# Order and size of the helper work in a recurrence with a router behind it: key copies ahead of fewer, larger spreads

## The chip, the core and the metric

The kernel runs on one core of a Trainium2 chip. The metric is the device time of one execution in microseconds (us), everywhere below; smaller is better. TensorE does matrix products into PSUM, VectorE, ScalarE and GpSimd (POOL in the rows) do elementwise work, SyncE (SP) issues most transfers.

## The reference, cut to what matters

```
x = x + attn(cond(x, cond_1024))            # 2 sequences of 1024 tokens, 256 channels, fp32
  # cond: shared expert + 2 of 8 experts for each token
  # attn: shift mixes, projections r, k, v, rate w; then, per head of 64 channels, along the sequence
  #   y_t = r_t (S + u k_t v_t^T);  S = diag(w_t) S + k_t v_t^T
  #   y is normed per head, scaled, shifted, multiplied with W_o
x = x + ffn(gelu(cond_1024 W_proj + b) W_u + x W_e)
  # ffn: logits of 16 experts, softmax, the best two;
  #   each: relu(h W1 + b1) W2 + b2, weighted with its probability
```

The change lies in the recurrence of `attn` and in the choice of two experts of 16 for `ffn`, with the lists of tokens for each expert's slots.

## The kernel before, in words

Constants, the first router, the shared expert and the slots of 8 experts come first, then `mix_and_project`; they end at 360 us and are not touched. At 702 us the slots of the second 16 experts begin (`expert_slots`, 47 slots of 128 tokens, then the sums); they are not touched either. Between them stands `recurrence`, which the change edits.

`recurrence` works on 16 tiles of 128 tokens (NT), in the order n = 0 to 15: 8 chunks of the sequence (j = n // 2) for 2 batches (b = n % 2). Within a chunk the products of pairs of tokens come from 7 levels (LEVELS): at level l a block of 2^l tokens meets the block before it. For each chunk

- `masks` (TensorE, L1152) and `factors` (ScalarE, L1326) make decay factors by exp: `wkv_left` for keys on odd n, `wkv_right` for r on even n, four of each, two PSUM buffers, one chunk or two ahead;
- `left_keys` (VectorE, L1478) writes the keys of six levels (`wkv_kq`), `right_rows` (L1492) those of r (`wkv_rd`);
- `put_apart` (ScalarE, L1336 and L1342) spreads them over `wkv_rp`, where the two heads of a half stand apart and zeros between them. It is called at the end of an even tile, for the chunk whose first product comes one tile later, and before `keys`.

For each tile, `weigh` (TensorE, L1172) forms 16 products in four units into `wkv_pa`, `choose` (VectorE, L1511) and `choose_wide` (ScalarE, L1353) pick their halves into `wkv_A`, `outputs` (TensorE, L1221 to L1233) forms y and the keys' sum for the state. The last needs `wkv_kt`, the turned keys copied by ScalarE in `keys` (L1385). `moments` (VectorE) adds y, advances the state, and takes mean and variance; POOL makes the inverse root in 12 small steps (`inverse_root`, L1439 to L1443); `normed` (ScalarE, L1379) writes `wkv_yn`; TensorE turns it and multiplies with W_o (`turn_yn`, `project`), `residual` adds to `x_tok`; then `turn_x` (L1195), `x_columns` (ScalarE, L1370), `hidden` (L1201 the hidden row, L1203 the logits), and `tokens` (VectorE, L1579) writes the row `wkv_hl` which SyncE stores. Each engine has its instructions in the order in which the loops `for n in range(FIRST, NT)` write them; semaphores alone tie the engines. There is no scheduler: what is written is the order.

Behind the loop stands the router (VectorE: `choose_experts`, `places`, `row_marks`, `slots_of_experts`, `slots_of_tokens`, `lists`; TensorE: `ranks`, `table`), in three batches of 12, 2 and 2 tiles. Its lists tell POOL which tokens to gather for slot 0 (L629).

## Time and profile before

| | us |
|---|---|
| median of 3 runs | 1075.52 (1074.93 to 1078.7) |
| profiled execution | 1081.19 |
| its span | 1079.5 |
| TensorE (PE) busy | 886.9 (82%) |
| VectorE (DVE) busy | 412.0 (38%) |
| ScalarE (ACT) busy | 312.1 (29%) |
| GpSimd (POOL) busy | 252.3 (23%) |

The execution that was profiled took 1.7 us more than its span. The busy shares are means over all stages; slots of experts with TensorE at nine tenths and the recurrence with less stand beside each other in them. Rows below are either instructions in order of time (start, duration, engine, line, what is written from what, shapes, count; in brackets the idle time of the engine ahead of it and who ended it), groups of them, waits, or pieces of the chain that ended last. An fp32 product is two passes on TensorE, so the count of products in rows of the trace is twice that of the program.

### The profile page before, as it was taken

Reading aid. Unit: us, or ns where it says so; the run is one execution under the profiler, and the core shown is the slowest. Engines: PE = TensorE matmul, PEld = TensorE weight load, DVE = VectorE, ACT = ScalarE, POOL = GpSimd, SP = SyncE. Lnnn points to the kernel's source line nnn. Section 1 sums busy time; section 2 is a strip of 40 time slices with the busy share of each in tenths; the row PEclk is TensorE's granted clock in tenths of the full one; section 3 lists DMA queues with packets and bytes.
Section 4 is the critical chain, followed back from the end, with each engine's and each line's share of the span. In section 5 each row is a group of like instructions: output and inputs, shape, how many; then the busy total and the mean of one; then the engine's idle time right before and its main releaser. Section 6 shows DMA issues by size and latency. Waiting matters only on the chain.

```text
span 1079.5 us, 15230 instructions
## 1 busy us (share of the span) xinstructions
PE 886.9 (82%) x4811; PEld 715.2 (66%) x4811; DVE 412.0 (38%) x1231; ACT 312.1 (29%) x855; POOL 252.3 (23%) x480
## 2 busy tenths in 40 slices
PE   6499999934999777787977785269999999999991
PEld 6356589822444446566766674269999999999990
DVE  0533234327674635655765447701111111111115
ACT  2011022200222444655445421012332332332230
POOL 1177012255200001212212211022222222222210
PEclk9999989966789978889988765579999999999996
DMA  8350079942100200000000000279999999999957
GB/s 270 115 200 34 0 247 347 356 135 78 39 1 0 60 0 2 0 6 11 11 5 11 11 11 10 103 283 346 346 337 336 345 341 339 356 342 339 344 193 243
DMA packets 76109, 176.83 MB, mean 164 GB/s; under 512 B 17967, under 2 KB 46978, under 8 KB 64034
## 3 DMA queue, kind: packets, MB, share of 16 engines
q1 hardware_dynamic: 64146, 148.38, 38.6%
q0 software_dynamic: 9744, 25.84, 6.7%
q10 hardware_dynamic: 2176, 2.10, 0.6%
q8 instruction: 19, 0.31, 0.1%
q14 instruction: 24, 0.20, 0.1%
HBM read 151.51 MB, written 24.77 MB: 163 GB/s over the span
## 4 chain that ended last, share of the span: by engine, by line
PE 42%; DVE 12%; ACT 6%; DMA 4%; issue 3%; POOL 1%; DVEq 0%; POOLq 0%; SPq 0%; ACTq 0%
PE b_yp L533 14%; PE b_hp L524 14%; ACT wkv_rp L1342 3%; PE wkv_pm L1152 3%; PE wkv_pa L1172 3%; DMA b_xr<-tokens,b_token 3%; DVE wkv_A L1511 2%; PE wkv_pk L1233 1%; PE wkv_pf L1201 1%; PE b_tp L513 1%; DVE wkv_state L1526 1%; PE wkv_py L1225 1%; DVE wkv_left L1622 1%; DVE wkv_stats L1551 1%; DVE wkv_rp L1676 1%
## 5 line engine op out<-in xcount | busy, mean ns | idle before, releaser
L524 PEld LDWEIGHTS b_hp<-b_xT,b_wa 128*128 128x128 f32 x1504 | 177.3, 194 | 4.1 <-issue 1.8
L524 PE MATMUL b_hp<-b_xT,b_wa 128*128 128x128 f32 x1504 | 177.8, 277 | 1.2 <-DVE b_xT L574 1.2
L563 ACT ACTIVATE b_hT<-b_hp,b_ba 128x128 f32<-128x128 f32 x376 | 102.3, 383 | 247.2 <-PE b_hp L524 247.2
L533 PE MATMUL b_yp<-b_wb,b_hT 128*128 128x256 f32 x752 | 169.9, 379 | 0.0
L533 PEld LDWEIGHTS b_yp<-b_wb,b_hT 128*128 128x128 f32 x752 | 139.3, 190 | 17.0
L623 POOL DMA_INDIRECT picked<-b_yo,b_dest x47 | 46.9, 997 | 249.5 <-DVE b_token L593 222.7
L1511 DVE COPY_PREDICATED wkv_A<-pick,wkv_pa 128x256 f32<-128x256 int32 x80 | 44.0, 550 | 103.0 <-PE wkv_pa L1172 101.4
L574 DVE COPY b_xT<-b_tp 128x256 f32<-128x256 f32 x47 | 20.0, 425 | 162.6 <-PE b_tp L513 162.6
L583 DVE TENSOR_TENSOR b_yo<-b_yp,b_bb 128x256 f32<-128x256 f32 x47 | 20.0, 425 | 146.7 <-PE b_yp L533 146.7
L1439 POOL TENSOR_TENSOR wkv_newton<-wkv_seed 128x4 f32<-128x4 f32 x48 | 14.3, 298 | 232.2 <-DVE wkv_seed L1562 229.7
L1152 PE MATMUL wkv_pm<-span,rate 128*128 128x512 f32 x128 | 65.0, 639 | 3.8 <-ACT wkv_left L1326 2.3
L1172 PEld LDWEIGHTS wkv_pa<-wkv_rp,wkv_kq 128*128 128x128 f32 x384 | 57.3, 229 | 8.4 <-issue 5.7
L1172 PE MATMUL wkv_pa<-wkv_rp,wkv_kq 128*128 128x128 f32 x384 | 59.4, 313 | 1.3 <-DVE wkv_A L1511 1.3
L629 POOL DMA_INDIRECT b_xr<-tokens,b_token x47 | 45.5, 968 | 56.2 <-DVE b_token L593 42.2
L524 PEld LDWEIGHTS a_hp<-a_xT,a_wa 128*128 128x128 f32 x312 | 41.1, 198 | 10.8 <-DMA a_wb<-in_W2e 3.9
L524 PE MATMUL a_hp<-a_xT,a_wa 128*128 128x128 f32 x312 | 44.0, 286 | 4.3 <-DMA a_wb<-in_W2e 2.9
L616 POOL DMA_DIRECT2D outs<-a_yo x39 | 21.2, 544 | 98.5 <-DVE a_yo L581 98.5
L201 POOL DMA_INDIRECT rows<-x_tok,a_row x32 | 31.3, 977 | 52.3 <-POOLq L309 42.9
L1152 PEld LDWEIGHTS wkv_pm<-span,rate 128*128 128x128 f32 x128 | 23.6, 207 | 27.0 <-issue 16.5
L533 PE MATMUL a_yp<-a_wb,a_hT 128*128 128x256 f32 x156 | 40.9, 386 | 0.0
L1342 ACT ACTIVATE wkv_rp<-wkv_rd 64x256 f32<-64x256 f32 x96 | 39.8, 414 | 1.1
L248 PE MATMUL hp<-xT,w 128*128 x64 | 32.0, 624 | 9.0 <-DVEq L273 9.0
(281 smaller groups left out, 1310.0 us busy)
## 6 DMA issues: line engine op xcount, KB each, us to landing
b_wa<-in_W SPq DMA_DIRECT2D x47, 1024.0 KB
...
```

Source lines behind the costliest of these rows:

```text
L201: pool.indirect_dma_start(d["rows1"], bass.IndirectOffsetOnAxis(t["a_row"][:, k, tt:tt + 1], 0), t["x_tok"][:, tt, :], None).then_inc(rows ...
L248: last = nc.tensor.matmul(o[:, c % 2, :], w[:, k, c * P:(c + 1) * P], t["xT"][:, k, bass.ds(g * (GT * P), GT * P)], start=(k == 0), stop=( ...
L524: last = nc.tensor.matmul(hp[b % 2][:, c // 4, c % 4, :], wa[b][:, k, c * P:(c + 1) * P], xT[b][:, k, :], start=(k == 0), stop=(k == KC - 1))
L533: last = nc.tensor.matmul(yp[b % 2][:, 0:D], hT[b][:, c, :], wb[b][:, c, :], start=(c == 0), stop=(c == C - 1))
L563: last = nc.scalar.activation(hT[b][:, c, :], hp[b % 2][:, c // 4, c % 4, :], ACT.Relu, bias=ba[b][:, c:c + 1])
L616: pool.dma_start(outs[bass.ds(s, 1), :, :].rearrange("s p c -> (s p) c"), yo[b][:]).then_inc(stored[b], 16)
L623: pool.indirect_dma_start(outs, bass.IndirectOffsetOnAxis(dest[b][:, 0:1], 0), yo[b][:], None).then_inc(stored[b], 16)
L629: pool.indirect_dma_start(xr[b][:], None, d["tokens2"], bass.IndirectOffsetOnAxis(token[b][:, 0:1], 0)).then_inc(rows_in[b], 16)
L1152: nc.tensor.matmul(pm[s % 2][:], rate[:, B * c + b, kk * P:(kk + 1) * P], span[:, side, :], start=True, stop=True).then_inc(masks_done, 1)
L1172: last = nc.tensor.matmul(pa[u % 2][:, place_l, c * CH:(c + 1) * CH], keys, rp[l][par][:, c * B + b].rearrange("p h n -> p (h n)"), start= ...
L1342: last = nc.scalar.activation(rp[l][par][hs, :, h, :], rd[l][hs].rearrange("p (q n) -> p q n", q=Q), ACT.Copy)
L1511: ins = nc.vector.copy_predicated(A[b][:].rearrange("p h (n s m) -> p h n s m", s=2, m=m)[:, :, :, 1, :], pick[:, l, :].bitcast(I32).rearr ...
```

## The change

The edits are these.

1. `put_apart` in two parts: part 0 (levels 0 to 3) behind `keys` on even n, part 1 (levels 4 to 6) at the start of the next odd n, ahead of `normed`. `wkv_rd` and `wkv_rp` become one tensor each, so that three levels are one activation of 64 x 768 elements. TensorE waits for part 0 at unit 0 and for part 1 at unit 2. For chunk 0 the parts stand ahead of the right factors and behind them.
2. `tokens(n - 4)` stands first in VectorE's tile, ahead of `choose`.
3. Zeros: VectorE writes the half for even chunks, POOL that for odd chunks.
4. `hidden` multiplies the logits first; in the tail `late_row` waits for them alone.
5. Behind the loop: the running counts `cum` on VectorE (L1599) are gone; TensorE adds them in `ranks` by products with ones, one for each tile, and VectorE writes one sum for each batch. The choices are split and mixed with the last tiles' work; the ranks of batch 0 stand behind the last output projection.
6. The row marks of batch 0 (24 comparisons on VectorE, L1622) become 24 Abs and 24 Relu on ScalarE; the table is in two halves, one for each choice.

```diff
-        def put_apart(c):
+        def put_apart(c, part):
...
-            if c >= 2:
-                act.wait_ge(weights_done, 4 * (2 * c - 2))
+            if part == 0:
+                act.wait_ge(consts, 1)
+                act.wait_ge(right_ready, c + 1)
+                if c >= 2:
+                    act.wait_ge(weights_done, 4 * (2 * c - 2))
...
+            some = slice(1, 4) if part == 0 else slice(4, LEVELS)
             for h in range(2):
                 hs = slice(HD * h, HD * h + HD)
...
-                    last = nc.scalar.activation(rp[l][par][hs, :, h, :], rd[l][hs].rearrange("p (q n) -> p q n", q=Q), ACT.Copy)
+                last = nc.scalar.activation(rp[par][hs, some, :, h, :],
+                                            rd[hs, some.start - 1:some.stop - 1].rearrange("p l (q n) -> p l q n", q=Q), ACT.Copy)
             last.then_inc(spread_ready, 1)
...
+            if n % 2:
+                put_apart((n + 1) // 2, 1)
             if n >= 2:
                 normed(n - 2)
...
-            if n % 2 == 0:
-                put_apart(n // 2 + 1)
             if n >= 0:
                 keys(n)
+                if n % 2 == 0:
+                    put_apart(n // 2 + 1, 0)
...
+        def row_marks(lo, hi):
+            act.wait_ge(places_ready, 1)
+            for kk in range(2):
+                for n in range(lo, hi):
+                    last = nc.scalar.activation(gap[:, kk, n, :], t["row_no"][:], ACT.Abs, bias=away[:, kk, n:n + 1])
+            last.then_inc(gaps_ready, 1)
+            act.wait_ge(gaps_ready, 1)
+            for kk in range(2):
+                for n in range(lo, hi):
+                    last = nc.scalar.activation(in_row[:, kk * NT + n, :], gap[:, kk, n, :], ACT.Relu,
+                                                scale=t["minus_token"][:, n:n + 1], bias=t["token_no"][:, n:n + 1])
+            last.then_inc(marks_ready, 1)
...
     def on_gpsimd(pool):
         steps = [0]
+        for l in range(1, LEVELS):
+            nc.gpsimd.memset(half(kq[l][1][:], 1 << l, 1), 0.0)
+        nc.gpsimd.memset(rp[1][:], 0.0)
...
+            if n >= 4:
+                tokens(n - 4)
             choose(n + 1, 0)
             choose(n + 1, 1)
             if n >= 1:
                 moments(n - 1)
-            if n >= 4:
-                tokens(n - 4)
...
-        choose_experts(0)
-        dve.wait_ge(h_done, NT - 2)
-        router_row(NT - 3)
+        choose_expert(0, 0)
+        late_row(NT - 3)
         tokens(NT - 3)
+        choose_expert(0, 1)
+        late_row(NT - 2)
+        tokens(NT - 2)
+        count_experts(0)
+        residual(NT - 1)
+        for kk in range(2):
+            choose_expert(1, kk)
+        count_experts(1)
         places(0)
-        residual(NT - 1)
-        row_marks(0)
...
+        late_row(NT - 1)
+        for kk in range(2):
+            choose_expert(2, kk)
+        count_experts(2)
         tokens(NT - 1)
-        choose_experts(1)
-        choose_experts(2)
         places(1)
         row_marks(1)
         slots_of_experts()
```

ScalarE at the end of an even tile and the start of the next, before (`wkv_rp` is what is spread, `wkv_kt` the turned keys, `wkv_yn` the normed y):

```order
L1336 ACTIVATE wkv_rp_1<-r_all 64x4x64 x2
L1342 ACTIVATE wkv_rp_1<-wkv_rd 64x4x64 x12
L1385 ACTIVATE wkv_kt<-wkv_pk 128x256
L1379 ACTIVATE wkv_yn<-wkv_y_1,wkv_off,wkv_inv 128x64 x4
L1326 ACTIVATE wkv_left<-wkv_pm 128x512 x2
```

The same place now:

```order
L1420 ACTIVATE wkv_kt<-wkv_pk 128x256
L1358 ACTIVATE wkv_rp<-r_all 64x4x64 x2
L1363 ACTIVATE wkv_rp<-wkv_rd 64x12x64 x4
L1401 ACTIVATE wkv_yn<-wkv_y_1,wkv_off,wkv_inv 128x64 x4
L1345 ACTIVATE wkv_left<-wkv_pm 128x512 x2
```

The copy of the keys has moved past the spreads, which are 6 instructions now and were 14; `wkv_yn` still stands behind all of them.

VectorE in an even tile, from the last work of the tile ahead (`x_tok`) to the pick of unit 2, before, without the small steps between statistics and seed:

```order
L1567 TENSOR_TENSOR x_tok<-x_tok,wkv_pz 128x256
L1511 COPY_PREDICATED wkv_A<-pick,wkv_pa 128x256
...
L1562 TENSOR_SCALAR wkv_seed<-wkv_seed 128x4
L1579 TENSOR_TENSOR wkv_hl<-wkv_pf,wkv_u_row 128x256
L1511 COPY_PREDICATED wkv_A<-pick,wkv_pa 128x16x16
L1567 TENSOR_TENSOR x_tok<-x_tok,wkv_pz 128x256
```

And now:

```order
L1609 TENSOR_TENSOR x_tok<-x_tok,wkv_pz 128x256
L1625 TENSOR_TENSOR wkv_hl<-wkv_pf,wkv_u_row 128x256
L1553 COPY_PREDICATED wkv_A<-pick,wkv_pa 128x256
...
L1604 TENSOR_SCALAR wkv_seed<-wkv_seed 128x4
L1553 COPY_PREDICATED wkv_A<-pick,wkv_pa 128x16x16
L1609 TENSOR_TENSOR x_tok<-x_tok,wkv_pz 128x256
```

`wkv_hl` has moved past the picks and the moments, to the start of the tile.

TensorE behind the loop, from the turn of the last y to the last tile's x, before (`wkv_pa` takes the ranks, `wkv_pz` the projection, `wkv_pf` x and the hidden row):

```order
L1181 MATMUL wkv_pz<-ident,wkv_yn 128x128 x2
L1241 MATMUL wkv_pa<-wkv_rp_0,before 128x192
L1243 MATMUL wkv_pa<-wkv_rp_0,ones 128x192
L1187 MATMUL wkv_pz<-wkv_wo,wkv_ynT 128x256 x2
L1195 MATMUL wkv_pf<-ident,x_tok 128x128 x2
```

And now:

```order
L1187 MATMUL wkv_pz<-ident,wkv_yn 128x128 x2
L1193 MATMUL wkv_pz<-wkv_wo,wkv_ynT 128x256 x2
L1254 MATMUL wkv_pa<-wkv_rp,before 128x16
L1256 MATMUL wkv_pa<-wkv_rp,ones 128x176
L1256 MATMUL wkv_pa<-wkv_rp,ones 128x160
...
L1256 MATMUL wkv_pa<-wkv_rp,ones 128x16
L1259 MATMUL wkv_pa<-wkv_rp,before 128x176
L1201 MATMUL wkv_pf<-ident,x_tok 128x128 x2
```

Two products for the ranks of batch 0 are 13, and they stand behind the projection; the hidden layer of tile 14 has moved ahead of the turn of the last y.

## Rows read from the trace of the kernel before

**Rows 1.** Busy us (instructions) by stretch: PE, PEld, DVE, ACT, POOL; granted clock; DMA.
```profile
510.00:543.00 33.00, 27.25 (x149) 21.53 (x149) 19.56 (x69) 18.10 (x47) 6.97 (x26) 0.86 0.03 9
638.00:652.00 14.00, 12.24 (x45) 9.97 (x45) 4.79 (x23) 3.01 (x8) 2.59 (x13) 0.50 0.06 19
```

**Rows 2.** TensorE's waits, 404 to 655: total us, times, longest.
```profile
PE wkv_pk L1233 <- ACT wkv_kt L1385: 27.6, 8, 5.2
PE wkv_pf L1195 <- DVE wkv_hl L1579: 16.0, 11, 2.1
```

**Rows 3.** The chain that ended last: start, us, what; tiles 0, 6, 8, 12, 15.
```profile
417.90 1.22 PE wkv_pk L1233 x4
...
510.53 1.22 PE wkv_pk L1233 x4
...
542.94 1.22 PE wkv_pk L1233 x4
...
605.34 1.22 PE wkv_pk L1233 x4
...
650.68 1.07 PE wkv_pk L1233 x4
```

**Rows 4.** Timeline of tiles 6 and 7, ScalarE and TensorE.
```profile
504.97 5.10 ACT L1342 ACTIVATE wkv_rp<-wkv_rd 64x256 f32<-64x256 f32 x12
...
510.53 1.22 PE L1233 MATMUL wkv_pk<-acc,wkv_kt 128*128 128x128 f32 x4 [3.77 <-ACT wkv_kt L1385]
...
512.40 2.77 PE L1172 MATMUL wkv_pa<-wkv_rp,wkv_kq 128*128 128x128 f32 x12
...
517.01 0.60 ACT L1326 ACTIVATE wkv_left<-wkv_pm 128x512 f32<-128x512 f32 x1 [5.07 <-PE wkv_pm L1152]
...
524.41 1.43 ACT L1379 ACTIVATE wkv_yn<-wkv_y,wkv_off,wkv_inv 128x64 f32<-128x64 f32 x4 [1.01 <-POOL wkv_off L1443]
...
525.57 0.69 PE L1233 MATMUL wkv_pk<-acc,wkv_kt 128*128 128x128 f32 x4
...
526.54 1.50 PE L1172 MATMUL wkv_pa<-wkv_rp,wkv_kq 128*128 128x128 f32 x12
```

**Rows 5.** Timeline, TensorE: turning x in an even tile and in a late one.
```profile
533.83 0.41 PE L1195 MATMUL wkv_pf<-ident,x_tok 128*128 128x128 f32 x2 [1.33 <-DVE wkv_hl L1579]
...
614.93 0.41 PE L1195 MATMUL wkv_pf<-ident,x_tok 128*128 128x128 f32 x2 [2.13 <-DVE wkv_hl L1579]
...
615.81 2.08 PE L1201 MATMUL wkv_pf<-wkv_wmx,wkv_xTt 128*128 128x256 f32 x4 [0.26 <-ACT wkv_xTt L1370]
```

**Rows 6.** Set-up: timeline, and one of POOL's groups (busy, mean ns).
```profile
360.98 3.28 DVE L1673 MEMSET wkv_kq<- 128x256 f32 x12
364.32 7.51 DVE L1676 MEMSET wkv_rp<- 128x512 f32 x14
...
375.88 1.28 ACT L1326 ACT_TABLE_LOAD   x1 [3.04 <-DVE wkv_kq L1478]
...
392.73 1.19 PE L1172 MATMUL wkv_pa<-wkv_rp,k_all 128*128 128x128 f32 x4 [6.64 <-ACT wkv_rp L1342]
...
L215 POOL MEMSET span<- 128x1024 f32 x1 | 1.0, 952 | 0.0
```

**Rows 7.** Timeline behind the loop.
```profile
649.72 0.96 PE L1229 MATMUL wkv_py<-wkv_bonus_sel,r_all 128*128 128x4 f32 x4
...
656.04 2.07 PE L1201 MATMUL wkv_pf<-wkv_wmx,wkv_xTt 128*128 128x256 f32 x4 [0.47 <-ACT wkv_xTt L1370]
...
667.34 6.24 DVE L1622 TENSOR_SCALAR wkv_left<-row_no,wkv_place,token_no 128x128 f16<-128x128 f32 x24
...
678.17 0.17 DVE L1531 TENSOR_TENSOR b_logits<-wkv_py,wkv_u_row 128x16 f32<-128x16 f32 x1 [4.06 <-PE wkv_py L1203]
...
685.04 0.28 DVE L1608 TENSOR_TENSOR wkv_rp<-wkv_rp,wkv_pa 128x32 f32<-128x32 f32 x2 [0.15 <-DVE wkv_rp L1599]
...
696.69 1.68 PE L1253 MATMUL wkv_pm<-wkv_right,wkv_left 128*128 128x47 f16 x32 [10.22 <-DVE wkv_right L1649]
```

More of the change, by code:

```diff
@@ L1015, in recurrence @@
     rate = t["rate"]
-    rd = [sb(f"rd{l}", [P, COLS // 2]) if l else None for l in range(LEVELS)]
+    rd = sb("rd", [P, LEVELS - 1, COLS // 2])
     kq = [two(f"kq{l}", [P, COLS]) if l else None for l in range(LEVELS)]
@@ L1020, in recurrence @@
     A = two("A", [P, HEADS, CH])
-    rp = [two(f"rp{l}", [P, Q, 2, HALF]) for l in range(LEVELS)]
+    rp = two("rp", [P, LEVELS, Q, 2, HALF])
     left, right = (sb(s, [P, Q, CH * 4]) for s in ("left", "right"))
@@ L1290, in on_tensor @@
         hidden(NT - 3)
+        turn_x(NT - 2)
+        hidden(NT - 2)
         turn_yn(NT - 1)
+        project(NT - 1)
         ranks(0)
-        project(NT - 1)
-        for n in (NT - 2, NT - 1):
-            turn_x(n)
-            hidden(n)
+        turn_x(NT - 1)
+        hidden(NT - 1)
         ranks(1)
@@ L1486, in right_rows @@
             if c:
[L1487 removed]
+                dve.wait_ge(spread_ready, 2 * c)
             if c >= 3:
@@ L1573, in condition_row, with late_row @@
             nc.vector.tensor_tensor(u_row[:, b, D:XD], u_row[:, b, D:XD], cw["br"][:], ALU.add).then_inc(urow_ready, 1)
+        def late_row(n):
+            dve.wait_ge(logit_done, n + 1)
+            need(count(router_row(n)))
         def tokens(n):
@@ new lines, in choose_expert @@
+            src, best = ((logits, top), (sel, second))[kk]
+            chain(nc.vector.tensor_reduce(best[:, part], src[:, part], AX.X, ALU.max))
+            chain(nc.vector.tensor_tensor(cand[:, part], src[:, part], best[:, part].unsqueeze(2).to_broadcast(wide),
+                                          ALU.is_equal))
+            chain(nc.vector.tensor_tensor(cand[:, part], cand[:, part], t["first2"][:, part], ALU.mult))
+            chain(nc.vector.tensor_reduce(order[:, part], cand[:, part], AX.X, ALU.max))
@@ L1595, in choose_experts, with count_experts @@
+            chain(nc.vector.tensor_tensor(oh[:, kk, part], cand[:, part], order[:, part].unsqueeze(2).to_broadcast(wide),
+                                          ALU.is_equal))
+            if kk == 0:
+                chain(nc.vector.scalar_tensor_tensor(sel[:, part], oh[:, 0, part], -3.0e38, logits[:, part], ALU.mult,
+                                                     ALU.add))
+        def count_experts(i):
+            lo, hi = BATCHES[i]
+            part = slice(lo, hi)
             chain(nc.vector.tensor_tensor(both[:, part], oh[:, 0, part], oh[:, 1, part], ALU.add))
-            if lo == 0:
-                chain(nc.vector.memset(cum[:, 0], 0.0))
@@ L1598, in choose_experts @@
-            for n in range(lo, hi):
-                chain(nc.vector.tensor_tensor(cum[:, n + 1], cum[:, n], both[:, n], ALU.add))
+            chain(nc.vector.tensor_reduce(counted[:, i], both[:, part].rearrange("p n e -> p e n"), AX.X, ALU.add))
+            if lo:
+                chain(nc.vector.tensor_tensor(counted[:, i], counted[:, i], counted[:, i - 1], ALU.add))
             dve.sem_inc(both_ready, 1)
@@ L1653, in lists @@
         def lists():
+            first, second_choice = table_p[:, 0:S2], table_p[:, S2:2 * S2]
             nc.vector.memset(t["b_dest"][:], 0)
```

118 lines of the change are left out of this document (58 added, 60 removed).

## The prediction, made before the changed kernel had run

> **What bounds the kernel now.** Times are us on the clock of the profiled execution. I read the chain that ended last first: the recurrence, its set-up and the router behind it stand from 360 to 702, and from there the chain is expert matmuls to the end, of which the change touches nothing. So everything is decided in 342 of 1079.5 us. The stretches [rows 1] show that no engine fills this stage: from 510 to 543 TensorE has 27.25 of 33 us, VectorE 19.56, ScalarE 18.10, and the clock granted to TensorE is 0.86 there and 0.50 from 638 to 652. The list of TensorE's waits from 404 to 655 names two that matter [rows 2]: 27.6 us for `wkv_kt` (ScalarE's copy of the turned keys, before L1233) and 16.0 us for `wkv_hl` (VectorE, before the transposes of L1195). Where L1233 starts gives the length of the tiles on the chain [rows 3]: twelve tiles from 417.90 to 605.34 (15.6 each; the pair 510.53 to 542.94 takes 32.4), and three without masks from there to 650.68 (15.1 each).
>
> The cause of the first wait is one place [rows 4]: on every even tile ScalarE spreads 12 pieces of `wkv_rd` (5.10 us, 0.425 each) and two of r, and only then copies the keys; TensorE sits for 3.77 us. It comes back slow: four products of L1233 take 1.22 us at 510.53 and 0.69 at 525.57, twelve of L1172 take 2.77 and 1.50. The granted clock (0.86 over this stretch) falls to its 1.2 GHz level after such a wait and is at 2.4 GHz again a few us later.
>
> **Loop: what goes.** (a) Keys come ahead of the spreads. At tile 6 they could start at 504.1, when the spreads start now (504.97 less two of r at some 0.43), and end at 504.5; TensorE wants them at 510.53 - 3.77 = 506.8. All 27.6 us go. (b) With the wait goes its slow restart: 0.53 + 1.27 = 1.8 us in the two groups of rows above; the same factor of 1.8 on the four other products, two transposes and two masks behind them makes 2.5 to 3. I take 2.5 for each of the six even tiles 0 to 10: 15 (bounds 0, were the clock to fall all the same, and 18). (c) `tokens` stands first in a tile, in VectorE's wait for `wkv_pa`, instead of behind the moments. TensorE then turns x with no wait for `wkv_hl`: 1.33 on even tiles, 2.13 on late ones [rows 5]. Of 16.0 I count 10, since a released TensorE meets ScalarE's and VectorE's results next, which are a fraction of a us behind.
>
> **Loop: what comes.** (d) The spreads now hold up others. A spread costs 0.425 for 256 elements, an exponential of 512 elements 0.60 [rows 4]; three levels in one (768 elements) lie between 0.425 and 3 x 0.425 = 1.28, and by the slope of the two rows at 0.78; I take 0.9, with some for the strides. First part 2 x 0.43 + 2 x 0.9 = 2.7, second 1.8. First part done at 504.5 + 2.7 = 507.2, when TensorE has done its key sums at 507.5: level. Then behind it on ScalarE: second part to 509.0, `wkv_yn` (1.43) to 510.4. TensorE wants to turn `wkv_yn` at 507.5 + 2.1 = 509.6 (four products of k and twelve at the fast clock). So 0.8 us of new wait, and near 1.8 once TensorE arrives 1.33 earlier because of (c). I take 1.75 for each of seven chunks: -12.3 (bounds 0 and 20). (e) Tiles 13 to 15 run at the slow level (L1201 takes 2.08 at 615.81; by the ratio of 1.22 to 0.69 it is 1.18 at the fast one) behind the 2.13 us wait. With it gone they may stay fast. A late tile is then bound by the seed's way VectorE, POOL, `wkv_yn`, TensorE, near 11 us; 15.1 less 2.1 is 13.0, so 0 to 2 each: +3. Loop: 27.6 + 15 + 10 - 12.3 + 3 = 43.
>
> For (b) and (e) the Trainium skill (TensorE: Matmul & The Clock Gate, Part 1) says the gate follows how busy TensorE has just been. By the rule waits of 1 us spread over a tile need not cost the level and (e) could be all 6 instead of 3; the trace agrees in so far as the 1.33 us wait of the fast tile is followed by no slow products.
>
> **Set-up.** (f) VectorE writes zeros from 360.50: 0.48 of state, 3.28 of kq, 7.51 of rp, 1.02 of A [rows 6]. Half of kq and rp (5.4 us) moves to POOL. ScalarE now waits 3.04 us for the first kq (375.88), free from 372.84 with u and the router's columns, which hang on loads and not on zeros. So 3.0 us, not 5.4. POOL: 3584 elements of rp at 0.95 per 1024 is 3.3, kq's six some 2, the bonus columns 1: done by 367 to 368; ScalarE asks for it at some 379. At four times that price POOL would be done by some 386 and cost 7. (g) TensorE starts the first weights at 392.73 after 6.64 us behind 14 spreads (5.95 in all). Now 2.7 of them stand ahead of the four right factors, where TensorE has two masks in store meanwhile (1.3 us of it come back), and the rest behind the factors, beside TensorE's first products: 5.95 - 1.4 = 4.5. Set-up: 7.5 (0 to 10).
>
> The Trainium skill (SBUF — State Buffer, Who interferes with whom) has VectorE and GpSimd share one pair of ports under an exclusive lock, but not for a VectorE instruction with at most one SBUF input outside the two-port modes, as a memset of zeros would be. By the lock the zeros would come one after the other and (f) would be 0, by the exception 3.0; no row here has both engines writing zeros together, and the sum takes the 3.0 from the waits alone.
>
> **Tail, 652 to 702.** Now [rows 7]: 24 row marks (6.24 us at 667.34) stand ahead of the last tile's logits (678.17), then two batches of choices (two equal halves of 685.04 - 678.17 less 0.45 for `wkv_hl`, 3.2 each), then the slots, and the table at 696.69. After: batch 1 is chosen while TensorE works, which takes 3.2 off what follows the last logits. The logits come after 13 rank products in place of 2; each has two passes, at 0.96/4 = 0.24 us a pass (slow clock, L1229), so 26 x 0.24 = 6.2 us on TensorE ahead of the last x. My line: the hidden layer of tile 13 starts at 656.04 and takes 3.0 with its logits (2.07 and some 0.9 of L1203); `wkv_hl`, turning and copying x add 1.5 and the same layer of tile 14 another 3.0: 663.5. Turning and copying yn (1.5) and the output projection (2.1, as L1201) end at 667.1, the ranks at 673.3, and the last x (1.3) and its logits (0.9, which now come first) at 675.5. That is 2.6 before 678.17; with `wkv_hl` moved too, places of batch 1 start 5.7 earlier. VectorE would be ready for the table at 691.0. But ScalarE's marks: places known at 673.3 + 2.3 = 675.6 (2.3: from the ranks to the first mark, seven small instructions now), then 24 Abs and 24 Relu of 128 elements, between 0.36 (`wkv_yn`, 64 elements) and 0.425 (256): I take 0.38, 18.2 us, done at 693.9. So ScalarE becomes what the table waits for; both halves of the table then run at once (1.7) and it ends at 695.6, now 698.4. Gain 3 (0 to 6.5, the latter if an activation costs 0.3 or TensorE ranks at the fast clock). The five instructions behind the table stay as many.
>
> **Sum.** 43 + 7.5 + 3 = 53.5. The profiled execution took 1081.19 (span 1079.5): 1027.7. The median shown is 5.7 lower: 1075.5 - 53.5 = 1022.0.
>
> **Rivals.** A, the wait only moves. The yn path (spread, `wkv_yn`, turn, `wkv_ynT`, projection) replaces the keys' path, new waits reach the upper bound 20, `wkv_hl` gives 5, no late tile turns fast, the tail gives 0: 27.6 + 12 + 5 - 20 + 7 = 32, 1043. For it: ScalarE has 18.1 us in 33 and is next in line behind TensorE; against: none of its later waits on POOL is on the chain now. B, wider spreads save nothing: 1.28 each, so 0.75 more for each part of a chunk; (d) grows by 7 x 1.5 = 10.5 and the set-up loses 1.5: gain 41.5, 1034. For it: elements are copied 64 partitions at a time; against: 512 elements cost 0.60. C, slower: TensorE stays at 1.2 GHz through the loop. A fast tile with its waits taken out is 12.2 us (525.57 to 542.94 less 3.77 and 1.33); at 1.77 times that 21.6, twelve of them 259 where 187.4 stand now, and the three late ones as now: +72, less 7.5 and 3: 1137. It begins to lose when some six tiles of twelve run slow (53.5 / 9.4). The place is the same first products behind `wkv_yn`, with 1.75 us of wait where 3.77 stood; for it only 0.50 at 638 to 652, against it that a level follows long waits here, and these shrink. D, the edits change nothing, since all seven spreads were hidden: excluded by the 27.6 on the chain, except as noise.
>
> **How the numbers follow.** Forecast 0.55, B 0.15, A 0.24, C 0.04, D 0.02. The forecast's own range is 1009 to 1033; A and B carry it to 1043, so 1008 to 1043. 0.5% is 5.4 us, about what a measurement of this kernel tells from no change. Faster 0.94, within 0.02, slower 0.04.
>
> **What would show it.** No wait of L1240 (now L1233) for `wkv_kt`; L1240 of tiles 6 and 8 26 us apart, not 32.4; a wait of 1 to 2 us before the transposes of `wkv_yn` on odd tiles; spreads of 0.9 us; the first weights near 385; the table's first product released by ScalarE's `wkv_left`. The forecast is wrong if the granted clock stays under 0.86 in the loop, if the two x 768 spreads cost 1.3, or if POOL's zeros run past 379.

## The result: 1003.0 us, below the range

The changed kernel takes 1003.04 us (median of 4 runs, 998.56 to 1007.02); the kernel before, run beside it, 1076.07. The ratio is 0.9317, interval 0.9273 to 0.9361: 73.0 us faster, where 53.5 were forecast. The sign and the mechanism of the first terms held; the size did not, and 1003 lies 5 us under the range. The profiled execution took 1007.02 (span 1005.4, mean granted clock 0.922; before 1079.5 and 0.888).

Where the time went, by stage, in the profiled executions. "Set-up" runs from VectorE's first zeros to the first product of the weights, "first" from there to the key sums of tile 0 (L1233, now L1240), then tiles 0 to 12 and 12 to 15 between starts of the same line, and the tail to POOL's first gather of slot 0 (L629). The same cuts serve for every kernel below.

| us | set-up | first | tiles 0–12 | tiles 12–15 | tail | sum |
|---|---|---|---|---|---|---|
| before | 32.2 | 25.2 | 187.4 | 45.2 | 51.2 | 341.2 |
| after | 22.2 | 18.3 | 148.4 | 35.4 | 45.7 | 270.0 |
| won | 10.0 | 6.9 | 39.0 | 9.8 | 5.5 | 71.2 |
| forecast | 7.5 | loop: 43 for these three | | | 3 | 53.5 |

Of the 74.1 that the spans differ by, 71.2 lie in the stage; 3.0 lie ahead of it, in code that is the same. Behind the gather they take 377.8 and 377.9. How far one execution of unchanged code lies from another is to be kept in mind for all that follows: in the sixteen profiles the part ahead of the stage takes 354.9 to 360.5 and the part behind the gather 377.3 to 381.8. The edited stages have their share of it: tiles 12 to 15, 35.4 here, take 31.9 in the profile of a_marks_dve, whose loop is the same.

The stretches, of before and of after: the stretch, its length, busy us (instructions) of PE, PEld, DVE, ACT, POOL, then the granted clock, the DMA share and GB/s.

```profile
417.90:605.30 187.40, 151.40 (x846) 122.66 (x846) 113.23 (x398) 98.35 (x248) 41.50 (x156) 0.88 0.02 7
605.30:650.50 45.20, 37.98 (x170) 33.19 (x171) 18.76 (x75) 11.81 (x34) 8.09 (x39) 0.65 0.04 12
```

```profile
398.10:546.40 148.30, 134.46 (x847) 107.61 (x847) 114.04 (x399) 88.28 (x201) 40.68 (x152) 1.00 0.03 9
546.40:581.80 35.40, 29.37 (x172) 26.19 (x172) 18.53 (x74) 15.42 (x38) 9.04 (x43) 0.82 0.04 14
```

TensorE runs the same instructions. In tiles 0 to 12 they take 134.46 us where they took 151.40, because the granted clock is 1.00 and not 0.88; in tiles 12 to 15 29.37 against 37.98. Together with 1.7 in the first tile that is 27.2 of the 55.8 won in the loop. The other 28.6 are waits: TensorE stood still for 49.0 in the loop and stands still for 20.4. The largest of them, from 398 to 582 (total, times, longest; the first row answers to the first of [rows 2]):

```profile
PE wkv_pk L1240 <- ACT wkv_kt L1420: 1.2, 1, 1.2
PE wkv_pz L1187 <- ACT wkv_yn L1401: 11.2, 9, 2.2
PE wkv_pa L1178 <- issue: 4.6, 7, 1.2
```

The 27.6 for `wkv_kt` are down to 1.2, the 16.0 for `wkv_hl` are gone from the list, and new are 11.2 for `wkv_yn` and 4.6 put down to "issue" before the first weights product of a chunk, which waits for the first part of the spreads.

One pair of tiles in the changed kernel's timeline, TensorE and then ScalarE (answers to [rows 3, 4]):

```profile
448.03 0.69 PE L1240 MATMUL wkv_pk<-acc,wkv_kt 128*128 128x128 f32 x4
449.06 0.68 PE L1178 MATMUL wkv_pa<-wkv_rp,k_all 128*128 128x128 f32 x4 [0.34 <-issue]
449.58 1.50 PE L1178 MATMUL wkv_pa<-wkv_rp,wkv_kq 128*128 128x128 f32 x12
452.20 0.44 PE L1187 MATMUL wkv_pz<-ident,wkv_yn 128*128 128x128 f32 x2 [1.11 <-ACT wkv_yn L1401]
...
473.82 0.69 PE L1240 MATMUL wkv_pk<-acc,wkv_kt 128*128 128x128 f32 x4
...
446.11 0.38 ACT L1420 ACTIVATE wkv_kt<-wkv_pk 128x256 f32<-128x256 f32 x1
446.37 0.89 ACT L1358 ACTIVATE wkv_rp<-r_all 64x256 f32<-64x256 f32 x2
447.27 3.42 ACT L1363 ACTIVATE wkv_rp<-wkv_rd 64x768 f32<-64x768 f32 x4
450.71 1.43 ACT L1401 ACTIVATE wkv_yn<-wkv_y,wkv_off,wkv_inv 128x64 f32<-128x64 f32 x4
```

The pair takes 473.82 − 448.03 = 25.8 (forecast 26, before 32.4). A wide spread takes 3.42 / 4 = 0.855 (forecast 0.9). The wait moved to `wkv_yn`, 1.11 on each of those tiles, and behind it the products still take 1.50: no slow restart here. It isn't so everywhere: between the key sums of tiles 12 and 13 a wait of 1.08 is followed by slow products (below, under a_hold_late).

Set-up and tail of the changed kernel (answers to [rows 6, 7]):

```profile
357.54 3.04 DVE L1722 MEMSET wkv_rp<- 128x3584 f32 x1 [1.16 <-PEq L717]
358.24 3.08 POOL L1456 MEMSET wkv_rp<- 128x3584 f32 x1
...
369.17 1.28 ACT L1345 ACT_TABLE_LOAD   x1
...
379.77 1.06 PE L1178 MATMUL wkv_pa<-wkv_rp,k_all 128*128 128x128 f32 x4
...
598.46 4.88 PE L1256 MATMUL wkv_pa<-wkv_rp,ones 128*128 128x176 f32 x22
606.14 7.11 ACT L1409 ACTIVATE wkv_rfull<-row_no,wkv_away 128x128 f16<-128x128 f32 x24 [1.76 <-DVE wkv_away L1668]
613.29 9.33 ACT L1414 ACTIVATE wkv_left<-wkv_rfull,token_no,minus_token 128x128 f16<-128x128 f16 x24
622.68 1.46 PE L1270 MATMUL wkv_pm<-wkv_right,wkv_left 128*128 128x47 f16 x32 [11.62 <-ACT wkv_left L1414]
```

The two engines' zeros run beside each other (VectorE's take 3.04 too where POOL writes none, in a_zero_dve), and ScalarE's second table load no longer waits (3.04 before). The table is released by ScalarE's marks, as forecast, which take 16.4 and not 18.2.

### The profile page after: what moved, and what is told of

Read it like the earlier page. It is cut to its first block, busy times and chain, and to the rows that moved or that the text cites. A ratio compares the mean times of both kernels' runs of the same rounds, so it can differ in the third digit from the quotient of the medians.

```text
span 1005.4 us, 15236 instructions
## 1 busy us (share of the span) xinstructions
PE 861.5 (86%) x4837; PEld 695.5 (69%) x4837; DVE 399.1 (40%) x1177; ACT 315.2 (31%) x839; POOL 256.7 (26%) x487
## 4 chain that ended last, share of the span: by engine, by line
PE 46%; ACT 6%; DVE 5%; DMA 3%; issue 3%; POOL 1%; DVEq 0%; POOLq 0%; ACTq 0%; SPq 0%
PE b_hp L524 16%; PE b_yp L533 15%; PE wkv_pm L1156 4%; DMA b_xr<-tokens,b_token 2%; PE wkv_pa L1178 2%; DVE wkv_A L1553 2%; PE wkv_pz L1193 1%; PE wkv_pf L1210 1%; ACT wkv_rp L1363 1%; PE b_tp L513 1%; ACT wkv_yn L1401 1%; ACT wkv_left L1414 1%; PE wkv_py L1232 1%; ACT wkv_rfull L1409 1%; DVE sum L694 1%
## 5 line engine op out<-in xcount | busy, mean ns | idle before, releaser
L629 POOL DMA_INDIRECT b_xr<-tokens,b_token x47 | 45.6, 970 | 50.8 <-DVE b_token L593 36.7
L1481 POOL TENSOR_TENSOR wkv_newton<-wkv_seed 128x4 f32<-128x4 f32 x48 | 11.4, 237 | 162.4 <-DVE wkv_seed L1604 159.9
L1178 PEld LDWEIGHTS wkv_pa<-wkv_rp,wkv_kq 128*128 128x128 f32 x384 | 48.0, 197 | 6.3 <-issue 5.7
L1178 PE MATMUL wkv_pa<-wkv_rp,wkv_kq 128*128 128x128 f32 x384 | 49.8, 280 | 0.4 <-DVE wkv_A L1553 0.4
L267 ACT ACTIVATE sig<-hp 128x512 f32<-128x512 f32 x16 | 9.6, 598 | 84.8 <-PE gp L248 84.8
```

Of the source, the lines that this page charges most:

```text
L629: pool.indirect_dma_start(xr[b][:], None, d["tokens2"], bass.IndirectOffsetOnAxis(token[b][:, 0:1], 0)).then_inc(rows_in[b], 16)
L1178: last = nc.tensor.matmul(pa[u % 2][:, place_l, c * CH:(c + 1) * CH], keys, rp[par][:, l, c * B + b].rearrange("p h n -> p (h n)"), start= ...
```

## The experiments

My theory after the result: the split of the spreads does what the prediction said (terms a, b, d), and the early `tokens` does far more than its waits, because the waits for `wkv_hl` also kept the late tiles at the slow clock level. The rival: the surplus comes from the wide spreads or another part. Ratios are to the kernel before in runs on the same chip. The first five start from the kernel before, the others from the changed one, unless said otherwise.

### Tokens first, alone (b_tokens)

```diff
+            if n >= 4:
+                tokens(n - 4)
             choose(n + 1, 0)
             choose(n + 1, 1)
             if n >= 1:
                 moments(n - 1)
-            if n >= 4:
-                tokens(n - 4)
```

> The kernel before with one edit: tokens(n - 4) first in VectorE's tile. Reckoned as in the prediction's step (c), a sum of waits of which part comes back: 10 us gained, 1066. If the waits for wkv_hl go whole and late tiles also come off the slow clock level: of the 16.0 us of waits the even tiles give about 1 each (the key copy behind the spreads still sets their end), the late ones 2.1 each plus 2 to 3 each from the clock, together 14 to 18, 1058 to 1062. In both, the wait for wkv_kt grows by up to 1.3 on each even tile, and the wait for wkv_hl is gone.

1055.70, ratio 0.9789 (0.9762 to 0.9815): 23 won, where (c) and (e) had 13. Tiles 0 to 12 give 7.4, since part of the freed time goes back into the wait for `wkv_kt`; tiles 12 to 15 give 13.4 (45.2 to 31.8). Their stretch, with one late product in the timeline (2.08 in [rows 5]):

```profile
592.70:624.50 31.80, 27.19 (x171) 24.24 (x171) 18.47 (x74) 12.02 (x34) 8.01 (x39) 0.87 0.04 13
...
601.12 1.13 PE L1201 MATMUL wkv_pf<-wkv_wmx,wkv_xTt 128*128 128x256 f32 x4 [0.26 <-ACT wkv_xTt L1370]
```

The granted clock there is 0.87 where it was 0.65. TensorE's own time falls by 10.8, the waits by the rest. Of the two sums put on record, both were too small.

### Keys ahead of the spreads, alone (b_order)

```diff
-            if n % 2 == 0:
-                put_apart(n // 2 + 1)
             if n >= 0:
                 keys(n)
+            if n % 2 == 0:
+                put_apart(n // 2 + 1)
```

> The kernel before with the key copy ahead of all 14 spreads, not split, not widened. If the place of the key copy is what was worth the time: 27.6 us of waits and 15 of slow restarts go, 1033. If the wait only moves to the first products of the next chunk, which need all spreads: they are ready at 504.5 + 5.95 = 510.45, wanted at 507.5, so 3.0 us of wait instead of 3.8, the clock falls as before, and wkv_yn comes behind it: gain 3 to 8, 1068 to 1073.

1065.71, ratio 0.9875 (0.9847 to 0.9903): 13 won. TensorE's waits, 412 to 640:

```profile
PE wkv_pa L1172 <- issue: 21.5, 6, 4.6
PE wkv_pf L1195 <- DVE wkv_hl L1579: 15.6, 9, 2.1
```

Moved alone, the wait goes from the keys to the first weights product, which needs all 14 spreads: 27.6 became 21.5. The order alone is worth 13, more than the 3 to 8 expected: 5.4 in the first tile, 2.3 in tiles 0 to 12, 4.9 in the late ones.

### The order and the split, spreads still 64x256 (b_split)

```diff
+            if n % 2:
+                put_apart((n + 1) // 2, 1)
             if n >= 2:
                 normed(n - 2)
...
-            if n % 2 == 0:
-                put_apart(n // 2 + 1)
             if n >= 0:
                 keys(n)
+                if n % 2 == 0:
+                    put_apart(n // 2 + 1, 0)
...
```

> The kernel before with the key copy first and the spreads in two parts with two signals, but one level in each instruction (14 instructions, 5.95 us) and tokens in the old place. By the prediction's own terms: first part 3.4, second 2.6; new waits 0.4 + 1.9 = 2.3 on each of seven chunks (16), 27.6 - 16 + 15 + 4 of set-up = 30 us gained, 1046. If the gain needs the wide instructions (the second part holds wkv_yn too long and the clock falls as before): 10 to 15, 1061 to 1066. If the clock returns more than was counted (level 2.4 GHz throughout): 36 to 40, 1036 to 1040.

1045.31, ratio 0.9684 (0.9647 to 0.9721): 33 won. The waits, 404 to 614:

```profile
PE wkv_pz L1183 <- ACT wkv_yn L1382: 11.8, 7, 2.0
PE wkv_pf L1197 <- DVE wkv_hl L1585: 11.5, 8, 2.1
PE wkv_pa L1174 <- issue: 6.8, 7, 2.0
```

In the loop it wins 28.9 (first 6.3, tiles 0 to 12 18.3, late tiles 4.3); the prediction's terms a, b and d make 30.3, or 26.6 with the 16 of new waits that the narrow spreads were reckoned to bring. Set-up gives 4.7 where (g) said 4.5; b_split_tok, with the same set-up, gives 3.3, and b_tokens, whose set-up is that of before, 1.3, so the size of (g) is known to some 1 us only.

### Idle products under the key wait (b_fill)

```diff
+            if n % 2 == 0 and n // 2 + 1 < NJ:
+                for i in range(FILL):         # FILL = 14
+                    nc.tensor.matmul(py[:, 384:512], t["ones"][:], t["ident"][:], start=True, stop=True)
             pe.wait_ge(kt_ready, n + 1)
```

> The kernel before with 14 products of ones by the identity into free columns of wkv_py put ahead of each wait for wkv_kt on even tiles 0 to 12: about 3.5 us of work in a wait of 3.8, whose result nobody reads. Nothing waits less. If the slow products behind the wait are the clock's doing and come from TensorE standing still, they run at the fast level: 2.5 to 3 us on each of six or seven tiles, 15 to 20 gained, 1056 to 1061, granted clock 0.95 or more in the loop. If the clock's share was not what the changed kernel won, no change: 1074 to 1079.

1066.09, ratio 0.9877 (0.9846 to 0.9907): 12.6 won by work that nothing reads, less than the 15 to 20 expected; in the profile the loop gives 9.2 of it. TensorE's timeline, two tiles:

```profile
500.24 0.71 PE L1237 MATMUL wkv_pk<-acc,wkv_kt 128*128 128x128 f32 x4 [0.54 <-ACT wkv_kt L1389]
...
501.24 1.50 PE L1173 MATMUL wkv_pa<-wkv_rp,wkv_kq 128*128 128x128 f32 x12
...
508.52 0.41 PE L1196 MATMUL wkv_pf<-ident,x_tok 128*128 128x128 f32 x2 [1.33 <-DVE wkv_hl L1583]
...
521.97 0.41 PE L1196 MATMUL wkv_pf<-ident,x_tok 128*128 128x128 f32 x2 [1.32 <-DVE wkv_hl L1583]
```

The slow restart is gone (0.71 and 1.50 where [rows 4] have 1.22 and 2.77), so it belongs to the idle time and not to the products. But the faster TensorE now meets the wait for `wkv_hl` on both tiles of a pair (12 times and 18.6 us, before 11 and 16.0), and 7.2 of the wait for `wkv_kt` stay. This is my account of why the gain was cut short as long as `tokens` stood late; b_split_tok bears it out in tiles 0 to 12, where the two parts together win more than apart.

### The split and tokens first together (b_split_tok)

The two diffs above at once, spreads still of 64x256.

> The kernel before with two parts of the change: the spreads in two parts, the first ahead of the exponentials, still 64x256 each (not merged), and the key copies of a tile ahead of its older sums' followers (tokens first). Set-up's memsets and the tail are those of before. Theory 1 (each part frees its own waits, and the clock of the late tiles is regained once): the gains add, 33.4 for the split and 23.0 for the key copies, 1078.5 - 56.4 = 1022; tiles 0 to 12 near 160, tiles 12 to 15 near 32. Theory 2 (both draw on one stock, the slow clock after a wait, so that the second finds part of it gone): 1030 to 1038, with tiles 0 to 12 near 167. Theory 3 (the copies are worth most once the spreads no longer stand before them, so that they add more than apart): under 1015.

(What this expectation and that of a_tokens_fill call key copies is `tokens`, as the diffs show.) 1029.01, ratio 0.9557 (0.9500 to 0.9613): 47.7 by the ratio, where the two apart make 33 + 23 = 56. The three intervals are 6, 4 and 3 us wide to either side, so the shortfall is hardly more than they leave open. By stages (won, us):

| | ahead | set-up | loop | tail | behind |
|---|---|---|---|---|---|
| b_split | 2.8 | 4.7 | 28.9 | 0.0 | −2.2 |
| b_tokens | 4.7 | 1.3 | 20.0 | 0.5 | −0.2 |
| b_split_tok | 3.6 | 3.3 | 46.4 | 0.5 | −1.3 |

In the loop the parts add up to within 2.5 us, 46.4 against 48.9, as the first theory said; the rest of the shortfall lies in code that one or both of the edits leave alone. Within the loop the cut between stages matters. Tiles 0 to 12 give 29.5 where the parts make 25.7, tiles 12 to 15 give 9.7 where they make 17.7. One reason stands in the timeline: in b_tokens TensorE's last long wait (5.41) lies ahead of the key sums of tile 12; with the split it comes behind them, in the late tiles, and brings its slow products along:

```profile
564.68 1.20 PE L1174 MATMUL wkv_pa<-wkv_rp,k_all 128*128 128x128 f32 x4 [2.21 <-issue]
565.67 2.77 PE L1174 MATMUL wkv_pa<-wkv_rp,wkv_kq 128*128 128x128 f32 x12
```

That tile takes 14.4 where b_tokens has 11.5. The last tile takes 11.2 and 10.3.

### Tokens late again in the changed kernel (a_tokens_late)

The diff of b_tokens, reversed.

> The changed kernel with tokens(n - 4) back behind the moments. By the sum of the prediction (10 of waits, 3 of the clock of late tiles) it loses 13: 1016. If the wait for wkv_hl is coupled to the clock: on TensorE at 2.4 GHz it stands on odd tiles too (1.33 on some twelve tiles, 2.1 on three late ones: 22) and the late tiles fall to the slow level (another 5 to 8): 1025 to 1033. The new waits for wkv_yn shrink by up to 1 us on odd tiles in both.

1024.41, ratio 0.9522 (0.9485 to 0.9560), 22 more than the changed kernel by the ratios: 11.1 in tiles 0 to 12 and 6.9 in tiles 12 to 15, with 15.7 us of waits for `wkv_hl` back in the loop. So the part is worth 22 to 23 from either end.

### The same, with idle products in the late tiles (a_tokens_fill)

```diff
             pe.wait_ge(o_taken, n + 1)
+            if 9 <= n < 13:
+                pe.wait_ge(exps_done, 8 * NJ)
+                for i in range(8):
+                    nc.tensor.matmul(pm[1][:, 256:384], t["ones"][:], t["ident"][:], start=True, stop=True)
             if n:
                 pe.wait_ge(h_ready, n)
```

> The changed kernel with the key copies back behind the older sums' followers (as in a_tokens_late, 1024.4), and in the tiles of n = 9 to 12 eight idle 128x128 products on TensorE ahead of its wait for the key sums, whose results nothing reads. Theory 1 (in tiles 12 to 15 the late copies cost mostly clock: short waits, then slow products): the idle products keep TensorE busy, the granted clock there rises from about 0.65 to over 0.8, and tiles 12 to 15 fall from 42.3 to 36-38, the median to 1018-1020. Theory 2 (the waits themselves and their chain are the cost, the clock is a by-product): the clock rises, and tiles 12 to 15 stay at 41-43, the median at 1023-1026, or worse by the idle products' own 0.5 to 1 per tile.

1012.37, ratio 0.9416 (0.9377 to 0.9454): 11.4 faster than a_tokens_late by the ratios. Tiles 12 to 15 of a_tokens_late and one turn of x:

```profile
555.10:597.40 42.30, 33.92 (x172) 30.11 (x172) 18.75 (x75) 11.00 (x32) 8.07 (x39) 0.75 0.04 13
...
564.64 0.41 PE L1201 MATMUL wkv_pf<-ident,x_tok 128*128 128x128 f32 x2 [2.13 <-DVE wkv_hl L1625]
...
566.20 2.05 PE L1210 MATMUL wkv_pf<-wkv_wmx,wkv_xTt 128*128 128x256 f32 x4
```

And of a_tokens_fill, the same place:

```profile
554.30:587.50 33.20, 29.35 (x219) 26.53 (x220) 18.75 (x75) 13.27 (x36) 8.02 (x39) 1.00 0.05 15
...
560.37 1.95 PE L1201 MATMUL wkv_pm<-ident,ones 128*128 128x128 f32 x16
...
563.84 1.11 PE L1214 MATMUL wkv_pf<-wkv_wmx,wkv_xTt 128*128 128x256 f32 x4
```

With `wkv_hl` as late as before but TensorE kept busy, the clock is granted in full, and the three tiles take 33.2 instead of 42.3. TensorE's own instructions take 29.35 less 3 x 1.95 of idle products, 23.5, where they took 33.92. The median gains more than either theory on record gave; tile 12, which has idle products too, adds 3.0 (15.1 to 12.2). So late `tokens` costs these tiles mostly clock. What it costs besides is small: a_hold_late below, with early `tokens` and the clock granted in full, takes 30.5, so 2.7 for three tiles.

### Spreads of one level each (a_wide_off)

```diff
-                last = nc.scalar.activation(rp[par][hs, some, :, h, :],
-                                            rd[hs, some.start - 1:some.stop - 1].rearrange("p l (q n) -> p l q n", q=Q), ACT.Copy)
+                for l in range(some.start, some.stop):
+                    last = nc.scalar.activation(rp[par][hs, l, :, h, :],
+                                                rd[hs, l - 1].rearrange("p (q n) -> p q n", q=Q), ACT.Copy)
```

> The changed kernel with one level in each spread (14 instructions for a chunk, in the same two parts). A wide one took 0.85 where three take 1.28, so each part is 0.86 longer, 1.7 for a chunk; first part before the first product of the chunk, second before wkv_yn. If both delays reach TensorE: 7 x 1.7 = 12, and 0.9 to 1.7 in the set-up: 1016. If the longer waits (1.2 and 2.0 in place of 0.3 and 1.1) also let the clock fall: 20 and more, 1023 or later. If ScalarE's time is slack: 1003 to 1006.

1010.56, ratio 0.9389 (0.9360 to 0.9418): 7.7 by the ratios, though the intervals touch. Tiles 0 to 12 take 4.3 more and the set-up 0.7; 3.9 more lie behind the gather, in code that is the same. The result lies between the cases on record (1003 to 1006, 1016, 1023). ScalarE's timeline:

```profile
447.06 4.16 ACT L1364 ACTIVATE wkv_rp<-wkv_rd 64x256 f32<-64x256 f32 x12
```

Twelve spreads take 4.16 here and 5.10 in [rows 4], of the same shape. b_split_tok, with ScalarE's work in this same order, has 5.12; there as before `wkv_rp` and `wkv_rd` are a tensor for each level, here they are one tensor each. Six chunks at 4.16 − 3.42 = 0.74 make 4.4, the 4.3 measured; six at 5.10 − 4.16 = 0.94 make 5.6, and b_split_tok's tiles 0 to 12 are 157.9 − 152.7 = 5.2 longer than these. What in that layout makes a spread 0.35 instead of 0.425 was not tried.

### `normed` ahead of the second part (a_yn_first)

```diff
-            if n % 2:
-                put_apart((n + 1) // 2, 1)
             if n >= 2:
                 normed(n - 2)
+            if n % 2:
+                put_apart((n + 1) // 2, 1)
```

> The changed kernel with normed(n - 2) ahead of the second part of the spreads. wkv_off is there in time (447.98 + 0.2 against the first part's end at 449.0), so wkv_yn is written 1.7 earlier and TensorE's wait of 1.11 before turning it goes on seven odd tiles; the second part ends 1.43 later, at 452.1, and unit 2 wants it at 452.8 or later. If so: -7 to -8, 995. If unit 2 has to wait after all, or the wait reappears at the projection: 1001 to 1004.

997.16, ratio 0.9263 (0.9238 to 0.9287). The waits, 397 to 575:

```profile
PE wkv_pz L1187 <- ACT wkv_yn L1401: 5.3, 4, 2.2
PE wkv_pz L1193 <- ACT wkv_ynT L1383: 1.6, 5, 0.9
```

The 11.2 for `wkv_yn` become 5.3, and tiles 0 to 12 take 143.4, 5.0 less, where 7 to 8 were expected. TensorE needs the second part only at unit 2, which is why it can stand behind; it waits for it once, 0.8 us.

### Idle products in the last tiles (a_hold_late)

```diff
+HOLD_YN = {11: 4, 12: 3, 13: 8}
...
+        def hold(products, bank=1):
+            pe.wait_ge(exps_done, 8 * NJ)
+            for i in range(products):
+                nc.tensor.matmul(pm[bank][:, 256:384], t["ones"][:], t["ident"][:], start=True, stop=True)
+
         def turn_yn(n):
+            if n in HOLD_YN:
+                hold(HOLD_YN[n])
             pe.wait_ge(yn_ready, n + 1)
...
         turn_yn(NT - 2)
+        hold(3)
         project(NT - 2)
```

> The changed kernel with products nobody reads (ones by identity into columns of a free PSUM bank) while TensorE waits: 4, 3 and 8 of them ahead of the turn of yn of tiles 11 to 13, 3 ahead of the projection of tile 14. If the slow stretch from 572 on (tile 15 takes 13.2 us, tile 14 took 9.9) is the clock's doing behind the wait of 2.17 us: tile 15 at the fast level, 2.5 to 3.5 saved, and 1 to 2 more in the first products behind the loop: 998 to 1000. If the clock falls for another reason: 1002 to 1004.

1001.95, ratio 0.9296 (0.9273 to 0.9319), which the ratio of the changed kernel does not tell from none; what it does to the late tiles shows in the rows. Tile 15 in the changed kernel and with the idle products:

```profile
571.52 0.44 PE L1187 MATMUL wkv_pz<-ident,wkv_yn 128*128 128x128 f32 x2 [2.17 <-ACT wkv_yn L1401]
572.86 2.08 PE L1193 MATMUL wkv_pz<-wkv_wo,wkv_ynT 128*128 128x256 f32 x4 [0.90 <-ACT wkv_ynT L1383]
```

```profile
569.97 1.95 PE L1186 MATMUL wkv_pm<-ident,ones 128*128 128x128 f32 x16
572.33 0.44 PE L1195 MATMUL wkv_pz<-ident,wkv_yn 128*128 128x128 f32 x2 [0.41 <-ACT wkv_yn L1410]
573.66 1.13 PE L1201 MATMUL wkv_pz<-wkv_wo,wkv_ynT 128*128 128x256 f32 x4 [0.90 <-ACT wkv_ynT L1392]
```

Tile 15 has no weights left to form, so it waits 2.17 and 0.90 and goes on at the 1.2 GHz level (2.08 for what takes 1.13): 13.2 us. With the idle products it takes 9.2, and tiles 12 to 15 30.5, at a granted clock of 1.00 where they had 0.82.

How long the slow level lasts differs between executions of the same code. The loop of a_marks_dve (below) is that of the changed kernel, and after the same two waits its hidden layer (L1210) is fast again. The changed kernel, then a_marks_dve:

```profile
548.20 1.11 PE L1178 MATMUL wkv_pa<-wkv_rp,k_all 128*128 128x128 f32 x4 [1.08 <-issue]
...
576.71 2.05 PE L1210 MATMUL wkv_pf<-wkv_wmx,wkv_xTt 128*128 128x256 f32 x4
```

```profile
546.04 0.68 PE L1178 MATMUL wkv_pa<-wkv_rp,k_all 128*128 128x128 f32 x4 [1.35 <-issue]
...
568.43 0.44 PE L1187 MATMUL wkv_pz<-ident,wkv_yn 128*128 128x128 f32 x2 [2.17 <-ACT wkv_yn L1401]
...
573.28 1.11 PE L1210 MATMUL wkv_pf<-wkv_wmx,wkv_xTt 128*128 128x256 f32 x4
```

Its tile 15 takes 10.4. In the five profiles with early `tokens` in the changed kernel and no idle products, tile 15 takes 10.4 to 13.2 and tiles 12 to 15 31.9 to 35.4; in the three with them (a_hold_all and a_best too) 9.1 to 9.2 and 30.5 to 31.9. So the idle products are worth 1 to 4 us in tile 15. The first rows of each also show that the length of the wait does not settle it: 1.08 is followed by products at the 1.2 GHz level (1.11 for four passes), 1.35 by products at 2.4 GHz (0.68).

### Zeros on VectorE alone (a_zero_dve) and marks on VectorE alone (a_marks_dve)

```diff
-        for l in range(1, LEVELS):
-            nc.gpsimd.memset(half(kq[l][1][:], 1 << l, 1), 0.0)
-        nc.gpsimd.memset(rp[1][:], 0.0)
...
-            nc.vector.memset(half(kq[l][0][:], 1 << l, 1), 0.0)
+            for par in range(2):
+                nc.vector.memset(half(kq[l][par][:], 1 << l, 1), 0.0)
+        nc.vector.memset(rp[1][:], 0.0)
```

> The changed kernel with all zeros written by VectorE again. By step (f) of the prediction the first keys come 4.6 later (3.04 of rp, 1.64 of kq), of which the wait that was seen before is 3.0: set-up 3.0 longer, 1006. If ScalarE's gap before its second table load is filled by less, since the loads for u end the wait: 0 to 1, 1003 to 1004.

1007.05, ratio 0.9332 (0.9310 to 0.9354). Set-up takes 26.0 where it took 22.2: 3.8, and (f) had 3.0. The same set-up takes 21.7 to 23.4 in the other profiles, so (f) is 2.6 to 4.3. ScalarE's wait ahead of its second table load is back, 3.64 for `wkv_kq`, which is the mechanism that (f) named.

```diff
         places(0)
+        row_marks(0)
         late_row(NT - 1)
...
         x_columns(NT - 1)
-        row_marks(*BATCHES[0])
...
```

> The changed kernel with the row marks of batch 0 on VectorE, behind places(0), and none on ScalarE. By the tail of the prediction they put 6.24 ahead of the last logits on VectorE, while the table no longer waits for ScalarE (1.2 us now, 622.68 against 621.46): 5 us slower, 1008. If VectorE's time there is hidden behind TensorE's ranks and the last x (late_row waits for the last logits anyway, some 0.1 now): 1003.

1011.48, ratio 0.9379 (0.9353 to 0.9404). The tail takes 48.7 where it took 45.7; the median, 6.7 by the ratios, moved by more than this 3.0. The changed kernel's tail, though, takes 42.2 to 45.5 in six other profiles whose tail is the same, so marks on VectorE cost 3 to 6.5; how much of the median that explains stays open, since the profiled execution was the fastest of its six. The marks, and the table behind them, in its timeline:

```profile
597.73 6.23 DVE L1672 TENSOR_SCALAR wkv_left<-row_no,wkv_place,token_no 128x128 f16<-128x128 f32 x24
...
619.70 1.59 PE L1270 MATMUL wkv_pm<-wkv_right,wkv_left 128*128 128x47 f16 x32 [10.29 <-DVE wkv_right L1701]
```

### Idle products to the end, and all that helped (a_hold_all, a_best)

a_hold_all is a_hold_late with more idle products in the tail, a_best is that with the order of a_yn_first:

```diff
         turn_yn(NT - 1)
+        hold(3)
         project(NT - 1)
...
         ranks(1)
+        hold(10)
         ranks(2)
+        hold(46)
         table()
+        hold(34, 0)
```

> a_hold_late with more idle products: 3 ahead of the last projection, 10 between the ranks of batches 1 and 2, 46 ahead of the table, 34 behind it until the first gathered tokens. If the slow level is what the tail pays: products of the tail 2 to 3 us shorter, and the first expert slot's 32 passes 3.6 in place of 6.3, together 4 to 6 below a_hold_late: 996 to 998. If the idle products come in the way of the table or of the first slot: 1003 or more.

998.55, ratio 0.9252 (0.9232 to 0.9272): 4.7 under a_hold_late by the ratios, just short of the 996 to 998 expected. The tail takes 41.9 where a_hold_late has 43.5.

> a_hold_all with wkv_yn ahead of the second part of the spreads. If the two gains add (6 for a_yn_first, 5 to 7 for the held clock): 989 to 993, below every kernel so far. If the earlier wkv_yn makes other waits longer than the idle products cover: as a_yn_first, 997.

991.36, ratio 0.9185 (0.9165 to 0.9204), within the 989 to 993 of gains that add; the fastest of the study, 87.4 under the kernel before beside it (1078.78). Its table in the timeline:

```profile
612.49 0.98 PE L1278 MATMUL wkv_pm<-wkv_right,wkv_left 128*128 128x47 f16 x32 [1.84 <-ACT wkv_left L1427]
```

The table takes 0.98 at full clock, 1.46 without. The tail's 41.9 against 45.7 is partly chance: without any idle product in the tail it took 42.2 to 45.7.

## Why the prediction was wrong

The step that failed is the pair (c) and (e), the worth of the early `tokens`: 10 + 3 forecast, 23 measured alone and 22 undone. The places were right, the two sizes were not. Term by term, from the two traces:

- (a) keys' wait: 27.6 forecast, 26.4 gone. Right.
- (b) slow restart: 15 forecast, 18 at most. TensorE's own time fell by 16.9 in tiles 0 to 12 and 1.7 in the first: 18.6. b_fill shows the mechanism; its size was low, since the granted clock went to 1.00.
- (c) 10 of the 16.0 for `wkv_hl` forecast, all 16.0 gone. I had assumed that a released TensorE meets results a fraction of a us behind; it meets `wkv_yn`, and this was already paid for in (d), so I took it off twice.
- (d) new waits: −12.3 forecast, −15.8 measured (11.2 + 4.6). In place and size near: 1.11 a pair at `wkv_yn` and 0.34 at the spreads in the middle of the loop, 1.45 where 1.75 stood. The surplus lies at the two ends: 1.17 and 1.03 at the spreads of early chunks, 1.08 at the last, and 1.49, 0.95 and 2.17 at `wkv_yn` in the last tiles.
- (e) the late tiles' clock: 3 forecast, 8.6 measured (12.9 in a_marks_dve's profile of the same loop). It is not all the work of `tokens`: the split alone, with `tokens` late, takes 4.8 off TensorE's own time there (b_split), `tokens` alone 10.8. The error is in the way it was worked out: I bounded a late tile from below at 13 us by the way of the seed through POOL, "near 11", and read the 15.1 as waits more than as clock. The rows at hand said otherwise: L1201 took 2.08 where 1.18 was reckoned for the fast level, and the granted clock was 0.50 from 638 to 652; over the three tiles it was 0.65, so most of TensorE's 38 us there ran slow. a_tokens_fill shows it by giving the clock back and leaving the copies late: 42.3 to 33.2.
- smaller waits not listed: 2.0 won.

The loop makes 26.4 + 18.6 + 16.0 − 15.8 + 8.6 + 2.0 = 55.8, forecast 43. Of the surplus of 12.8, (c) and (e) make 11.6; the misses of (b), (d), (a) and the small waits nearly cancel.

For (e) the Trainium skill (TensorE: Matmul & The Clock Gate, Part 1) has the clock follow how busy TensorE has just been. I had named "all 6" as what the rule would give and taken 3; the trace gave 8.6, so neither was enough. Rows stand for the rule: after the 1.11 us wait of a full tile the products take 1.50, after the 2.17 and 0.90 of tile 15, which is short of work, L1193 takes 2.08. In tile 13, though, 1.08 of wait was followed by slow products and, in another profile of the same loop, 1.35 by products at 2.4 GHz; what decides it in such a case no run here shows.

Set-up: 7.5 forecast, 10.0 measured. (f) is 3.8 by a_zero_dve where 3.0 stood, (g) 4.7 by b_split where 4.5 stood; what gives the remaining 1.5 no run here shows, and single profiles of one set-up lie up to 1.7 apart. For (f) the rows of the two memsets, 3.04 from 357.54 on VectorE and 3.08 from 358.24 on POOL, show no loss from running together. The Trainium skill (SBUF — State Buffer, Who interferes with whom) gives the lock an exception for such a memset, and the trace agrees with the exception: by the lock (f) would have been 0.

Tail: 3 forecast, 5.5 measured. The bound named was right (ScalarE's marks release the table), their price was not: Abs takes 7.11 / 24 = 0.296 and Relu 9.33 / 24 = 0.389, where I took 0.38 for both; that is 1.8 of the 2.5. The ranks' counting took 4.88 for 22 of the 26 passes, which were reckoned at 6.2 together. The measured tail, 45.7, is the longest of seven profiles of this same code (42.2 to 45.7), so its gain is 5.5 to 9 and the forecast 3 was further off than this one profile says. The last 3.0 of the spans' difference are in code ahead of the stage that did not change: they are chance, and no term stood for them.

Of the rivals, A was right that the wait moves to `wkv_yn`, wrong that it would take the gain along; B fell with 0.855 a spread, C with a granted clock of 1.00, D with 73 us.
